# Decoder layer in fp32 on one core: maxima one unit behind, weights split and set up in pieces

## What was changed

SHIFT goes from 3 to 1, so that nine of a group's ten units of maxima are in its own body. The row of maxima is transposed and copied at unit 3 (unit 0 in body (-1, 3)). The value matmuls of a pair of units come one unit later, and so does the saving of the sums. The split of Wq and Wk is made first for the columns of head group 0 alone; the columns of the other groups and Wv follow after body (-1, 0). Body (-1, 2) makes both of its projections at its start and its first value projection at unit 3, and the ffn set-up is cut into pieces that stand in bodies (-1, 1), (-1, 2) and (-1, 3) on each engine.

```diff
-    SHIFT = 3
+    SHIFT = 1
-        FFN_SETUP = (-1, 1)
+        FIRST_PASS = (-1, 2)
+        def row_unit(i, g):
+            return 0 if (i, g) == (-1, 3) else 3
+        def first_value_unit(i, g):
+            return 3 if (i, g) == FIRST_PASS else 0
+        def first_rows(w):
+            return w[:, 0:2 * NG:NG, :, :]
+        def other_rows(w, which):
+            return w[:, which * NG + 1:(which + 1) * NG, :, :]
...
 @block.tensor
+                    if (i, g) == FIRST_PASS:
+                        pe.wait_ge(w_lo_ready, 2)
+                        for which in (0, 1):
+                            project_qk(st["A"][1], which)
+                    if (i, g) == (0, 0):
+                        ffn_weights_done()
...
-                        if st["N"] and n == 0:
+                        if st["N"] and n == 1:
                             attend((8, 9), st["N"][1], first_tile - UNITS)
...
-                            if n in (2, 4, 6, 8):
-                                attend((n - 2, n - 1), st["C"][1], first_tile)
+                            if n in (3, 5, 7, 9):
+                                attend((n - 3, n - 2), st["C"][1], first_tile)
...
-                        if st["A"] and n in (1, 2):
+                        if st["A"] and n in (1, 2) and (i, g) != FIRST_PASS:
...
-                        if st["M"] and n == 4:
+                        if st["M"] and n == row_unit(i, g):
                             pe.wait_ge(max_ready, n_max_ready.up())
...
-                        if values_pair(i, g) and n in (0, 5):
+                        if values_pair(i, g) and n in (first_value_unit(i, g), 5):
...
+                        if (i, g) == FIRST_PASS:
+                            if n == 5:
+                                pe.wait_ge(small_loaded, 64)
+                                ffn_largest()
+                            if n == 7:
+                                ffn_scale()
+                            if n == 8:
+                                ffn_low_rank()
+                            if n == 9:
+                                ffn_bias_rows()
-                    if (i, g) == FFN_SETUP:
-                        ffn_weights()
 @block.scalar
-                last = copy(by_row(w_hi, c), by_head(w_raw, c))
+                last = copy(first_rows(by_row(w_hi, c)), first_rows(by_head(w_raw, c)))
...
-                        if st["N"] and n == 1:
+                        if st["N"] and n == 2:
                             act.wait_ge(pv_done, n_saved.up(UNITS))
...
+                        if st["M"] and n == row_unit(i, g):
+                            (the copy and DMA of the row of maxima, ahead of stage N's unit 4)
...
-                        if st["M"] and n == 5:
-                            (the same)
...
+                    if (i, g) == (-1, 0):
+                        other_weights()
 @block.vector
+                        if (i, g) == FIRST_PASS:
+                            if n == 5:
+                                ffn_scale()
+                            if n == 7:
+                                ffn_inverse()
+                        if (i, g) == (-1, 3) and n == 0:
+                            ffn_weights()
+                    if (i, g) == (-1, 0):
+                        other_weights()
+                    if (i, g) == (-1, 1):
+                        ffn_largest()
```

More of the change, by code:

```diff
@@ L320, in score_products, with qk_unit @@
             return last
-        FFN_SETUP = (-1, 1)
+        FIRST_PASS = (-1, 2)
+        def qk_unit(i, g):
+            return 0 if (i, g) == FIRST_PASS else 1
+        def row_unit(i, g):
+            return 0 if (i, g) == (-1, 3) else 3
+        def first_value_unit(i, g):
+            return 3 if (i, g) == FIRST_PASS else 0
         def by_head(w, c):
@@ L430, in split_terms, with ffn_largest @@
                 return ((a_hi, b_hi), (a_hi, b_lo), (a_lo, b_hi))
-            def ffn_weights():
+            def ffn_largest():
                 pe.wait_ge(setup_dve, 1)
                 nc.tensor.transpose(acc_bank[0:1, 0:P], scal[:, 0:1], ident[:, :]).then_inc(setup_pe, 1)
-                pe.wait_ge(small_loaded, 64)
                 for c in range(CC):
@@ L439, in ffn_weights, with ffn_scale, ffn_low_rank @@
                 last.then_inc(setup_pe, 1)
+            def ffn_scale():
                 pe.wait_ge(setup_dve, 2)
                 mm(acc_bank[:, 0:1], ones[0:1, 0:P], scal[0:1, 1:2], start=True, stop=True).then_inc(setup_pe, 1)
+            def ffn_low_rank():
                 pe.wait_ge(setup_act, 1)
@@ L445, in ffn_weights, with ffn_bias_rows, ffn_weights_done @@
                 last.then_inc(setup_pe, 1)
+            def ffn_bias_rows():
                 pe.wait_ge(setup_dve, 3)
                 mm(acc_bank[:, 0:C], ones[0:1, 0:P], bias_row, start=True, stop=True).then_inc(setup_pe, 1)
+            def ffn_weights_done():
                 pe.wait_ge(setup_act, 2)
                 pe.wait_ge(wf_ready, 1)
-                pe.wait_ge(w_lo_ready, 2)
                 pe.wait_ge(wo_loaded, 16)
@@ L567, in body @@
                                    False, max_scored)
-                        if st["N"] and n == 0:
+                        if st["N"] and n == 1:
                             attend((8, 9), st["N"][1], first_tile - UNITS)
                         if st["C"]:
-                            if n == 2:
+                            if n == 3:
                                 if g % 2 == 0:
@@ L590, in body @@
                                                 ident[:, :]).then_inc(max_psum, 1)
-                        if values_pair(i, g) and n in (0, 5):
+                        if values_pair(i, g) and n in (first_value_unit(i, g), 5):
+                            if (i, g) == FIRST_PASS:
+                                pe.wait_ge(w_lo_ready, 3)
                             project_v(values_pair(i, g)[1], n // 5)
+                        if (i, g) == FIRST_PASS:
[8 more added lines that the diff above has]
+                                ffn_bias_rows()
                         if st["N"] and n == 4:
@@ L647, in _, with other_weights @@
             for c in range(CC):
-                last = copy(by_row(w_hi, c), by_head(w_raw, c))
+                last = copy(first_rows(by_row(w_hi, c)), first_rows(by_head(w_raw, c)))
             last.then_inc(w_hi_ready, 1)
-            def ffn_weights():
+            def other_weights():
+                for which in (0, 1):
+                    for c in range(CC):
+                        last = copy(other_rows(by_row(w_hi, c), which), other_rows(by_head(w_raw, c), which))
+                last.then_inc(w_hi_ready, 1)
                 copy(w_hi[:, :, 2 * W:], w_raw[:, :, 2 * W:]).then_inc(w_hi_ready, 1)
[L654 to L657, removed]
             def body(i, b):
@@ L693, in body @@
                             layernorm(2, x2, x2n, n - 2)
+                        if st["M"] and n == row_unit(i, g):
+                            m_slot = st["M"][1]
+                            act.wait_ge(max_psum, n_row.up())
+                            wait(act, max_stacked, n_row_free.up(16) - 32)
+                            copy(max_row[:, m_slot % 2, :], misc[0][0:G * NT, 0:P]).then_inc(max_row_ready, 1)
+                            wait_apart(act, const_ready, (max_row_ready, n_row.now()))
+                            nc.scalar.dma_start(stack_q[STACK:STACK + 1, m_slot, :, :].bitcast(F32),
+                                                max_row[:, m_slot % 2, :].bitcast(F32)).then_inc(max_stacked, 16)
                         if st["N"] and n == 4:
@@ L710, in body @@
                             last.then_inc(inv_ready, 1)
-                        if st["M"] and n == 5:
[L712 to L719, removed]
+                        if values_pair(i, g) and n in (first_value_unit(i, g) + 1, 5):
                             act.wait_ge(v_psum, n_v.up())
-                            if n == 1:
+                            if n != 5:
                                 wait(act, pv_done, n_values.up(2 * UNITS) - UNITS * SLOTS)
@@ L747, in body @@
                             copy(x2[:, :, :], x1[:, :, :]).then_inc(x1_kept, 1)
-                    if (i, g) == FFN_SETUP:
-                        ffn_weights()
+                        if (i, g) == FIRST_PASS and n == 6:
+                            act.wait_ge(setup_pe, 2)
+                            copy(a_t, sum_bank[0:RANK, 0:C]).then_inc(setup_act, 1)
+                        if (i, g) == FIRST_PASS and n == 9:
+                            act.wait_ge(setup_pe, 5)
+                            copy(bias_bc[:, :], acc_bank[:, 0:C]).then_inc(setup_act, 1)
+                    if (i, g) == (-1, 0):
+                        other_weights()
             turn.batches(act, body, N_BATCH)
@@ L775, in _, with other_weights, ffn_largest @@
             vec = nc.vector
-            def ffn_weights():
+            def other_weights():
                 dve.wait_ge(w_hi_ready, 2)
```

(15 more changed lines are left out.)

## What the kernel has to compute

```python
# 1: causal self-attention, 16 heads of width 32, Wq, Wk, Wv: 256 x 512, Wo: 512 x 256
n = layernorm(x); q, k, v = split_heads(n @ Wq, n @ Wk, n @ Wv)
x = x + merge(softmax(mask(q k^T / sqrt(16))) v) @ Wo
# 2: "cross" attention inside each token: its 16 heads of width 16 against the 16 heads of ctx
n = layernorm(x); x = x + softmax(mask(n_h . ctx_k / sqrt(16))) @ ctx    # per token, 16 x 16
# 3: ffn with a weight quantized to int4 steps, a bias and a low-rank term
s = max|W| / 7;  Wq4 = clip(round(W / s), -8, 7) * s
n = layernorm(x); x = x + n @ Wq4 + bias + (n @ a) @ b
```

## Where the time went without the edit

| | before |
|---|---|
| median of 3 runs | 923.08 us (922.64 to 927.23) |
| the profiled execution's own time | 918.79 us |
| its span in the profile | 917.0 us |
| PE matmul busy | 708.1 us (77%) |
| DVE busy | 659.5 us (72%) |
| ACT busy | 394.0 us (43%) |
| POOL busy | 522.1 us (57%) |
| mean granted TensorE clock | 0.91 |

### Its profile

The page is one execution under the profiler, slowest core; times in us unless marked ns, Lnnn a source line. Parts: engine busy times, 40 slices in busy tenths (PEclk is TensorE's granted clock), DMA queues, the critical chain, the costliest instruction groups (busy, mean ns, idle before and its releaser), DMA issues.

```text
span 917.0 us, 14890 instructions
## 1 busy us (share of the span) xinstructions
PE 708.1 (77%) x5099; PEld 469.6 (51%) x5099; DVE 659.5 (72%) x1200; ACT 394.0 (43%) x750; POOL 522.1 (57%) x434
## 2 busy tenths in 40 slices
PE   2679898988898988998898889888989897351023
PEld 2455555745565555565666556655665564140022
DVE  3544354436667876889678977897769777989983
ACT  3114455344534545545544554455444553510101
POOL 4000000033667685668766786678676876867972
PEclk9779999999999989999999999999999998775555
DMA  4786566556575557555655665566565600101000
GB/s 150 101 106 93 70 91 84 104 65 78 78 117 76 75 76 122 75 72 104 100 88 76 103 94 93 78 103 99 66 80 105 99 2 25 40 6 34 0 22 24
DMA packets 47927, 70.46 MB, mean 77 GB/s; under 512 B 4849, under 2 KB 22530, under 8 KB 47874
## 3 DMA queue, kind: packets, MB, share of 16 engines
q1 hardware_dynamic: 46850, 69.52, 49.7%
q10 hardware_dynamic: 1024, 0.26, 0.3%
HBM read 14.98 MB, written 4.19 MB: 21 GB/s over the span
## 4 chain that ended last, share of the span: by engine, by line
PE 45%; DVE 18%; DMA 18%; issue 9%; ACT 7%; POOL 2%; ACTq 0%; DVEq 0%; SPq 0%; POOLq 0%
PE misc L427 22%; DMA stack_q<-max_row 16%; PE acc_bank L427 7%; PE exp_bank L427 6%; PE max_bank L427 6%; DVE head_out L839 4%; DVE neg_max L834 2%; ACT probs L668 2%; PE sum_bank L427 2%; DVE head_scores L839 2%; DVE prod L314 2%; DVE k_lo L896 2%; POOL prod L1093 2%; ACT misc L708 2%; DMA stack_k<-k_lo 1%
## 5 line engine op out<-in xcount | busy, mean ns | idle before, releaser
L668 ACT ACTIVATE probs<-exp_bank 128x512 f32<-128x512 f32 x320 | 188.0, 592 | 242.3 <-PE exp_bank L427 238.8
L1093 POOL TENSOR_TENSOR prod<-head_probs,ctx_sb 128x256 f32<-128x256 f32 (+3 forms) x128 | 236.0, 1876 | 23.9 <-DVE head_out L839 21.9
L834 DVE TENSOR_REDUCE neg_max<-max_bank 128x1 f32<-128x512 f32 (+1 forms) x192 | 130.7, 685 | 95.1 <-PE max_bank L427 94.4
L427 PE MATMUL exp_bank<-stack_q,stack_k 97*128 97x384 f32 (+3 forms) x512 | 151.1, 358 | 38.8 <-DMA stack_q<-max_row 35.5
L314 POOL TENSOR_TENSOR prod<-x1n,ctx_sb 128x256 f32<-128x256 f32 (+2 forms) x112 | 174.9, 1594 | 6.3 <-ACT x1n L638 5.4
L427 PE MATMUL acc_bank<-probs,values 128*32 128x512 f32 (+3 forms) x1024 | 159.3, 452 | 18.2 <-ACT probs L668 14.5
L427 PE MATMUL max_bank<-stack_k,stack_q 96*128 96x384 f32 (+3 forms) x512 | 156.8, 368 | 5.1 <-DVE neg_max L834 4.1
L427 PE MATMUL sum_bank<-probs,ones 128*32 128x512 f32 (+3 forms) x1024 | 159.6, 454 | 0.0
L834 DVE TENSOR_REDUCE seg_max<-max_bank 128x4 f32<-128x512 f32 x128 | 87.1, 687 | 86.4 <-PE max_bank L427 85.2
L1026 POOL TENSOR_TENSOR ln_var<-ln_mv,eps 128x4 f32<-128x4 f32 x24 | 5.2, 218 | 220.6 <-DVE ln_mv L820 220.6
L427 PEld LDWEIGHTS exp_bank<-stack_q,stack_k 97*128 97x128 f32 x512 | 84.6, 195 | 65.1 <-DMA stack_q<-max_row 33.9
(11 more groups left out here) (115 smaller groups left out, 1240.0 us busy)
## 6 DMA issues: line engine op xcount, KB each, us to landing
stack_q<-q_hi SPq DMA_DIRECT2D x64, 256.0 KB, 5.4
stack_k<-k_hi SPq DMA_DIRECT2D x64, 256.0 KB, 8.1
stack_q<-q_lo SPq DMA_DIRECT2D x32, 256.0 KB, 6.6
stack_k<-k_lo SPq DMA_DIRECT2D x32, 256.0 KB, 9.6
x_in<-in_x SPq DMA_DIRECT2D x8, 512.0 KB, 3.5
ctx_sb<-in_ctx SPq DMA_DIRECT2D x32, 128.0 KB, 2.8
x<-in_x SPq DMA_DIRECT2D x8, 512.0 KB, 7.4
out<-y_sb SPq DMA_DIRECT2D x8, 512.0 KB, 3.2
```

Source lines behind the costliest of these rows:

```text
L427: return nc.tensor.matmul(*args, **kw)
L668: nc.scalar.activation(probs[:, (UNITS * g + n) % PTR, :], exp_bank[n % 2][:, :], ACT.Exp, scale=SCALE).then_inc(exp_done, 1)
L834: vec.tensor_reduce(o, v, axis=AX_X, op=ALU.max, negate=True).then_inc(max_taken, 1)
L1093: last = gp.tensor_tensor(pv_prod[:, COFF[j]:COFF[j + 1]].rearrange("p (q d k) -> p q d k", q=4, k=keys), head_probs[:, 4 * j:4 * j + 4, N ...
```

## On the chip

The edit saved 3.5% of the run time.

The changed kernel takes 889.25 us (886.11 to 895.96, 4 runs) where the kernel before, beside it, takes 922.86 us (918.35 to 927.23, 4 runs): a ratio of 0.9646, 95% interval 0.9573 to 0.9718. The profiled execution took 888.48 us, its span is 886.7 us. PE is busy for 706.9 us, as before (708.1 us), so 29 of the 30 us between the spans are idle time of PE that is gone.

A forecast was written before the change was run, and what follows sets the result against it. It took TensorE to set the pace in the bodies, held back mainly by the row of maxima. Bodies win 35.5 + 10 - 18, so 27 us, and the start 8 us: 923 - 27 - 8 = 888 us, range 868 to 912.

The forecast's parts named there:

- 27 us into the repeated bodies: Bodies with a stage C: 35.5 us of transfer waits plus 10 us of copy waits, less 18 us of new waits.
- What bounded the bodies: 32 bodies with a stage C: TensorE, about 91% busy, is held back mainly by the row of maxima, 55.9 us.
- Nearly all of the 35.5 us should go: TensorE's waits for the row's transfer, at most 3.7 us each: the row leaves 3 to 4 us earlier, removing nearly all.
- Half of the 20.4 us for the row's copy: TensorE's waits for the row to be copied out of its bank: about half go, entered as 10 us.
- 18 us of new waits, mainly for stacked operands at unit 1: Next body's unit 1: operands leave some 10 us in, land about 10 us later; 18 us taken off the gain.
- The slower side: Unit 1, every body: stacked operands a microsecond later than the row was, about 935 us; slower by over 0.5%: 0.08.
- 8 us from the start: Start: about 5 us from three quarters of two 3.8 us splits leaving the path, 3 us from moving ffn set-up.

## Looking back

### Why the prediction was right, and which steps of it were wrong

The prediction of 888 us stands beside 889.25 us measured, and its direction and its main mechanism were right. That the sum came out within 2 us is luck: it put 27 us into the repeated bodies and 8 us into the start, and the traces show 32.1 us and 0.2 us, with 2 us lost behind the last body; inside the 27 us, a gain of 35.5 us that came out as 9.7 us was made up by 10.4 us more than forecast from the row's copy and by 13.9 us that were not in the sum.

**What bounded the bodies: right.** It said that PE's idle time in the repeated bodies comes mainly from the row of maxima, and that the row must leave earlier. (Its busy share of about 91% is that of 300 to 700 us; over 64 to 790 us it is 89%.) With the row alone put back to its old units the changed kernel took 927.54 us, all of the gain and more. With the weights split and set up as before, and only the loops changed, it took 893.65 us.

**"Nearly all of the 35.5 us should go": wrong.** PE's wait for the row's transfer fell from 35.5 to 25.8 us only. The step took the time from issue to landing as fixed, and it is not: its median rose from 7.8 to 9.4 us as the row left closer behind the stack transfers, the six transfers of 256 KB that carry a body's q and k into the stacked operands. In the body that the prediction read, the row left 12.25 us after the start of the body instead of 15.2 us, and landed only about 1.5 us sooner in it. What helped the transfer is a place in the order of issue: in that body and in 11 others of 29 the row went from behind six stack transfers to behind five. In the other 17 it is still behind all six, and there it lands 14.5 us after the first of them, as good as the 14.7 us of the kernel before. The direct test changed nothing but the order of issue: with SyncE holding back k's three transfers until the row was copied, the row took 5.1 us in the median, PE waited 0.8 us for it in all, and the kernel took 857.65 us.

**Half of the 20.4 us for the row's copy: too little.** All of it went, as the copy no longer stands behind the normalization. PE's waits for the exponentials ahead of the value matmuls, 13.9 us, went too, and were not in the sum.

**18 us of new waits, mainly for stacked operands at unit 1: near in size, wrong in kind.** The reading that the last part of the stack leaves some 10 us into a body was low: in the kernel before it leaves 9.8 to 13.7 us in. Even so, in the changed kernel's repeated bodies the stacked operands were late once, 4.2 us in the first of them. The new waits are small ones, 20.6 us together: 8.8 us for DVE's maxima, 7.7 us for the copy of the values, and 4.1 us more than before for the exponentials ahead of exp_bank. The slower side named there, stacked operands late in every body at about 935 us, did not come.

**8 us from the start: wrong.** Stage C begins 4.4 us earlier, but the second body only 0.2 us. The new start in the old loops took 927.45 us, a ratio of 1.0033 (1.0006 to 1.0060). The split of the other groups' weights, 3.12 us on ACT and as much on DVE, still stood ahead of the first q_lo and k_lo. And with the maxima one unit behind, the first body needs the third group's operands earlier than its transfers, issued up to 57.06 us, can land: 67.67 us.

**The main cause of the outcome.** In each of the repeated bodies the row of maxima is transposed, copied and sent ahead of the normalization instead of behind it. That is the whole gain of 33.6 us: with the row alone put back to its old place the kernel took 927.54 us. It works in two ways. The row's bank comes free early, and the 20.4 us that PE waited for its copy are gone (15.5 us of them came back with the row put back). PE also waits less for the row's transfer, 25.8 us where it was 35.5 us before and 44.6 us with the row put back, and in 12 of the 29 bodies that stack operands the row also gets ahead of the last stack transfer: those 12 are 19.2 us shorter in all than in the kernel before. The price hidden in the change is that its later value matmuls let the transfers of k_hi get ahead of the row: with the value matmuls at their old units and all else as changed, the kernel took 853.87 us. That this works through the order of issue, and not through PE's own order, is shown by the 857.65 us of the kernel that reorders the issue alone.

What the freed bank and the earlier landing would each win alone was not measured apart, as the run that put the row back moved both, and what won the other 13 us of the repeated bodies, outside those 12, is not traced to one wait. What limits the 854 us kernel was not followed up.

### What to carry to other kernels

A small transfer that work waits for should be issued ahead of the bulk transfers, also when another engine issues them: in these kernels what counted was how much had been issued before it, not its own 8 KB, and leaving 2 us earlier behind the same six transfers brought next to nothing. A copy that frees a bank should likewise not stand behind work that it does not need. So read, for the transfer that releases the body, which bulk transfers were issued before it, and ask of every reordering on a compute engine what it does to that order. Where only the order is wrong, one wait on the queue of the bulk transfers can be worth more than rearranging the engines.

### What the runs showed of the hardware

Two queues do not keep a small transfer apart from a large one. The row went by q10 and the stack by q1, and yet its median time from issue to landing was 1.8 us with no stack transfer of its body ahead of it, 5.1 us with three, 9.3 us with five, and 10.1 us with six issued close ahead (7.8 us in the kernel before, where the row follows the sixth by about 2 us). The Trainium skill, "DMA: Bandwidth & Descriptors", section "Issuing engines are not separate DMA queues", says that transfers from different engines run on the same 16 DMA engines; the traces agree. The Trainium skill, in the same page's section "Queues, rings and completion order", says that each DMA engine takes turns between the queues that it has work for, at packet granularity. In effect the row got no such turn here, and the measurement decides: q10 moved none of the row's packets for 6.2 us after the issue while q1 moved about 60 to 80 packets each microsecond. Whether the row's packets already stood in their queue in that time, the trace does not show.

A wait of TensorE is sometimes followed by slower matmuls. In the 19th body of the kernel with the new start alone, after a wait of 1.70 us for the row and 2.1 us of work, the value projection took 2.86 us at a granted clock of 0.50, the lower of the two levels, 1.2 GHz (windows: length, busy time of PE, PEld, DVE, ACT, POOL, clock, DMA share, GB/s):

```profile
484.80:487.00 2.20, 2.13 (x22) 1.08 (x22) 1.13 (x3) 0.60 (x1) 2.10 (x3) 0.90 0.01 2
487.00:490.00 3.00, 3.00 (x15) 2.83 (x13) 2.49 (x4) 0.00 (x0) 3.00 (x3) 0.50 0.00 0
```

The same stretch of the kernel before, after a wait of 1.66 us, ran at 1.00 in 1.63 us, so the length of the wait alone does not tell:

```profile
483.40:485.40 2.00, 1.96 (x22) 1.10 (x22) 0.97 (x3) 0.60 (x1) 1.89 (x3) 1.00 0.03 9
485.40:487.10 1.70, 1.70 (x17) 1.58 (x13) 1.70 (x3) 0.00 (x0) 1.70 (x2) 1.00 0.00 0
```

The mean granted clock of the profiled executions was 0.91 before and after, 0.893 with the new start alone and 0.887 with the row late. The profiled execution of the kernel before is at the top of its own spread, though: in 19 more it was 0.894 to 0.910, against 0.887 to 0.896 in ten each of the other two. No run held the clock fixed, so what it costs them is not shown.
